# First projection of a fused two-layer transformer: queries and keys from three one-pass products of high and low parts, and ten slots of weighed values in place of eleven

## The chip, the cores and the metric

The kernel runs on the 8 cores of one Trainium2 chip. Every core runs the same program; each computes the first attention and the first feed-forward for all tokens, and a share of what follows. The metric is the device time in microseconds (us) of the slowest core, from one execution to the next the same within some tenths of a per cent. A core has a matrix engine (TensorE, PE in the rows), a vector engine (VectorE, DVE), an activation engine (ScalarE, ACT), a general one (GpSimd, POOL) and a queue that issues transfers here (SyncE, SP). Each works through its own instructions in order and waits on semaphores for the others.

## The reference

The change lies in the first of four blocks, the attention over 4 batches of 1024 tokens of width 128, with 16 heads of width 64:

```
x = x + layernorm(attention(layernorm(x)))          # the block of this change
    q, k, v = x @ wq.T, x @ wk.T, x @ wv.T          # float32, 1024 x 1024 a batch
    q, k = rotary(q), rotary(k)
    probs = softmax(causal(q @ k.T * 64 ** -0.5))
    out = (probs @ v) @ wo.T
x = x + layernorm(ffn(layernorm(x)))                # silu(gate) * up, down
x = x + layernorm(attention_1(layernorm(x)))        # 16 heads of width 8, own tokens
x = x + layernorm(attention_and_experts(layernorm(x)))   # 4 x 4 attention, 8 experts
```

All of it is in float32.

## The kernel before

**Tiling.** Heads are worked in pairs (two heads of 64 rows fill the 128 partitions): 8 pairs a batch, 32 in all (`ALL`), numbered g. A pair's scores are computed with keys on the partitions, in 8 key tiles kt of 128, against two chunks c of 512 queries; the causal half leaves 12 units (`UNITS`). Before the scores of a pair can be exponentiated, a running maximum for each query is found in 9 visits (`VISITS`, function `max_visit`), on TensorE and VectorE.

**Precision.** Scores are already computed from high and low parts: `QH` and `QL` are the high and low part of the rotated queries, `DH` and `DL` those of the differences of keys, and each is of the type float32r, which TensorE takes in one pass. ScalarE makes the high part by a copy that rounds (`high_part`, `high_differences`), VectorE or GpSimd the low part by a subtraction (`query_low_parts`, `key_low_parts`). The projections of queries and keys, `project` (L475 to L482), are plain float32 products of a 128 x 128 block of weights and 512 tokens. A float32 product stands in the trace as two records.

**Pipeline over pairs.** While the scores of pair g are exponentiated, pair g+1 has its maxima found and pair g+2 is projected and rotated. The order on each engine is written out by hand in its function `pair` or, for VectorE, in the loop of its block. On TensorE, pair g runs: for kt = 0 to 3 the scores of tile kt+1, a visit for pair g+1, the weighing of values with tile kt, with two projections of pair g+2 (its keys) in steps 0 and 1; then the rest of the tiles with the values of g+1 and the visits of g+2; and last the first two projections (queries) of pair g+3. On VectorE, `turn` rotates each projected chunk in three steps (a product that reads the bank of PSUM and so frees it, a shuffle, a sum), between the visits' reductions. On ScalarE, `exponentials` of each unit alternate with copies out of PSUM and the high parts. `bank` names the two banks that projections, visits, values, sums and transposed tokens share; `take` makes TensorE wait until the last user has let go.

**Transfers.** SyncE's loop (L390 on) issues for each g: the sums of the softmax to rows (L362), the weights of queries and keys of pair g+3 (`load_wqk0`, L341, after the rotation of pair g+2 is done), the inverted sums out and back spread over 64 partitions (L367, L372), the value weights of g+2 (L345), and the rows of maxima of g+1 (L355), which the scores read as a fourth product (`ones_row`, `MR`).

**Output.** The weighed values of a pair are drained to a slot of `outT`, scaled by the inverse sums (`scale_out`), and when a batch's 8 are there, `project_out` multiplies them with `wo` in two halves, at the ends of two pairs of the next batch (6 such pairs in all). The next batch's tokens are normalised and turned around in the pair with g % 8 = 5 (`transposed_x`, `drain_x`), 3 times.

## Time and profile before

| | us |
|---|---|
| median of 3 executions (lowest, highest) | 1518.5 (1517.7, 1525.7) |
| the profiled execution | 1519.1 |
| its span, first to last instruction, slowest core | 1517.2 |
| spans of the eight cores | 1512.6 to 1517.2 |
| TensorE busy | 1347.5 (89%) |
| VectorE busy | 1064.3 (70%) |
| GpSimd busy | 940.8 (62%) |
| ScalarE busy | 723.3 (48%) |

Busy shares are means over stages with different limits. The first attention lasts from the start to about 1010 us and is a repeated pattern of 32 pairs; the rest follows from there. Outside the span the profiled execution has 1.9 us more. In the rows below, "f32" stands for float32 and float32r alike where the operand is float32r, so that the tile's name tells which it is: `xT` and `w` are float32, `ops` and `parts` float32r.

### The profile page before, as it was taken

To read this page: it belongs to the slowest core of one execution; us is meant where nothing else is said; L and a number is where in the kernel's file an instruction comes from. 1 tells how busy PE (TensorE), PEld (TensorE's weight loads), DVE (VectorE), ACT (ScalarE), POOL (GpSimd) and SP (SyncE) were. 2 spreads that over 40 slices of the span, in tenths; PEclk is the share of its full clock that TensorE was granted. 3 is DMA by queue.
4 is the path that set the end of the run, shared out by engine and by line. 5 is a ranking of instruction groups with operands and counts; after the bars stand their busy time and mean duration, and the time that the engine had idled before them with its cause. 6 is when DMAs were issued, how large, how long until landed. Compare 5 with 4: busy or idle time off the path is not lost. (4 is left out here: it accounts for less than half of the span.)

```text
span 1517.2 us, 27866 instructions; the slowest of 8 cores (1512.6 to 1517.2 us)
## 1 busy us (share of the span) xinstructions
PE 1347.5 (89%) x10568; PEld 795.6 (52%) x10568; DVE 1064.3 (70%) x1779; ACT 723.3 (48%) x1095; POOL 940.8 (62%) x734
## 2 busy tenths in 40 slices
PE   3699999999999999999999999999898569997396
PEld 1255555555665555665555566555565235553164
DVE  4778888888779888779888867883336575652523
ACT  1154545454445545445545444555445645665032
POOL 2178887888779888679987867998333332420000
PEclk9599999999999999999999999999998689998598
DMA  4000100010000010000010000101040000000000
GB/s 115 4 7 21 40 22 21 22 40 22 21 22 21 25 37 22 21 21 21 25 37 21 21 21 21 38 21 46 15 156 0 0 1 1 1 2 2 0 1 8
DMA packets 19973, 36.38 MB, mean 24 GB/s; under 512 B 3904, under 2 KB 13824, under 8 KB 19456
## 3 DMA queue, kind: packets, MB, share of 16 engines
q1 hardware_dynamic: 19840, 34.59, 8.2%
q8 instruction: 85, 1.39, 0.4%
q14 instruction: 48, 0.39, 0.1%
HBM read 33.50 MB, written 0.52 MB: 22 GB/s over the span
## 5 line engine op out<-in xcount | busy, mean ns | idle before, releaser
L1391 POOL TENSOR_TENSOR area<-area 128x640 f32<-128x640 f32 (+5 forms) x256 | 334.0, 1332 | 3.2 <-ACT area L1086 3.1
L1598 DVE TENSOR_REDUCE mxs<-ms 128x2 f32<-128x1024 f32 (+3 forms) x283 | 237.0, 866 | 75.8 <-PE ms L510 70.3
L545 PE MATMUL st<-ops 64*128 64x512 f32 (+3 forms) x2304 | 276.8, 357 | 13.5 <-ACT area L1086 9.8
L1086 ACT ACTIVATE area<-st 128x1024 f32<-128x1024 f32 (+3 forms) x256 | 197.8, 806 | 185.5 <-PE st L545 102.6
L545 PEld LDWEIGHTS st<-ops 64*128 64x128 f32 x2304 | 197.2, 185 | 136.1 <-issue 109.8
L1508 DVE TENSOR_TENSOR extra<-ms,area 128x1024 f32<-128x1024 f32 x128 | 153.7, 1221 | 68.8 <-PE ms L481 67.9
L571 PE MATMUL av<-area 128*64 128x512 f32 (+3 forms) x1024 | 198.0, 501 | 0.0
L1391 POOL TENSOR_TENSOR area<-area,p_more 128x768 f32<-128x768 f32 (+3 forms) x128 | 173.7, 1377 | 3.3 <-ACT p_more L1086 3.3
L1343 POOL TENSOR_TENSOR rstd<-var,neghalf 128x4 f32<-128x4 f32 (+3 forms) x29 | 33.8, 1164 | 197.6 <-DVE var L1525 181.5
L1006 ACT ACTIVATE ops<-area 128x1024 fp32r<-128x1024 f32 x96 | 101.5, 1057 | 107.4 <-DVE area L1508 77.4
L1598 DVE TENSOR_REDUCE mxs<-st 128x2 f32<-128x1024 f32 (+2 forms) x101 | 121.2, 1204 | 39.1 <-PE st L502 22.8
L481 PE MATMUL ms<-xT,w 128*128 128x512 f32 x256 | 141.1, 658 | 3.3 <-ACT xT L1006 1.7
L1086 ACT ACTIVATE p_more<-st 128x1024 f32<-128x1024 f32 (+2 forms) x128 | 98.9, 806 | 86.2 <-PE st L545 47.6
L502 PE MATMUL ms<-ops 64*128 64x512 f32 (+1 forms) x566 | 111.0, 407 | 16.1 <-ACT area L1006 7.0
L1508 DVE TENSOR_TENSOR area<-extra 128x512 f32<-128x512 f32 x128 | 113.8, 892 | 4.2
L1837 DVE TENSOR_REDUCE mxs<-ms 128x1 f32<-128x512 f32 x128 | 85.4, 688 | 39.3 <-PE ms L842 38.9
L1006 ACT ACTIVATE area<-ms 128x512 f32<-128x512 f32 (+1 forms) x99 | 59.0, 597 | 111.0 <-PE ms L585 77.9
L571 PE MATMUL av<-p_more,area 128*64 128x512 f32 (+3 forms) x512 | 100.2, 498 | 0.0
L1463 POOL TENSOR_TENSOR parts<-parts,area 128x512 fp32r<-128x512 f32 x32 | 40.7, 1277 | 91.1 <-ACT area L1227 90.7
L1562 DVE STREAM_SHUFFLE extra<-extra 128x512 f32<-128x512 f32 x128 | 94.0, 737 | 0.0
L571 PEld LDWEIGHTS av<-area 128*64 128x64 f32 x1024 | 60.8, 136 | 51.2 <-issue 35.0
L1374 POOL TENSOR_TENSOR ops<-area,ops 128x1024 fp32r<-128x1024 f32 x32 | 84.8, 2651 | 2.5 <-ACT ops L1006 2.5
(202 smaller groups left out, 2357.3 us busy)
## 6 DMA issues: line engine op xcount, KB each, us to landing
area<-inverse SPq DMA_DIRECT2D x64, 256.0 KB, 3.9
area<-wmoe SPq DMA_DIRECT2D x8, 514.0 KB, 13.0
w<-wl SPq DMA_DIRECT2D x32, 128.0 KB, 2.1
w<-wl SPq DMA_DIRECT2D x32, 64.0 KB, 1.9
rows<-area SPq DMA_DIRECT2D x128, 2.0 KB
area<-late SPq DMA_DIRECT2D x1, 1622.5 KB, 8.7
x_all<-x_in SPq DMA_DIRECT2D x1, 1536.0 KB, 13.9
area<-rope SPq DMA_DIRECT2D x1, 1024.0 KB, 10.7
```

The source lines that it names most:

```text
L481: nc.tensor.matmul(take(j % 2), w0[:, kind, :], xT[:, batch_of(g) % 2, c * CH:(c + 1) * CH], start=True, stop=True).then_inc(full_dve, 1)
L502: last[h] = nc.tensor.matmul(to[:, h, off:off + width], QH[u][r, i * P:(i + 1) * P], KH[g % 2][r, c * CH:c * CH + width], start=True, stop ...
L545: last[h] = nc.tensor.matmul(st_pair[c][:, h, a - c * CH:CH], k[r], q[r, a:z], start=(kt == 0 and n == 0), stop=(n == len(products) - 1), ...
L571: mm = nc.tensor.matmul(av[h * C0:(h + 1) * C0, a:z], v0[:, g % 2, kt, h * C0:(h + 1) * C0], p0[(TILES * g + kt) % SPARE][:, h, a:z], star ...
L1006: return nc.scalar.activation(dst, src, ACT.Copy)
L1086: nc.scalar.activation(p0[(TILES * g + kt) % SPARE][:, :, a:z], st_pair[c][:, :, a - c * CH:CH], ACT.Exp, scale=SCALE0).then_inc(exps, 1)
L1374: nc.gpsimd.tensor_tensor(DL[g % 2], dk, DH[g % 2].bitcast(F32), ALU.subtract).then_inc(klo_done, 1)
L1391: done = nc.gpsimd.tensor_tensor(total[:, cols], total[:, cols], this[:, cols], ALU.add)
L1508: return nc.vector.tensor_tensor(dst, a, b, op)
L1562: nc.vector.stream_shuffle(turned[:, j % 2, 1], turned[:, j % 2, 1], SWAP).then_inc(dve_own, own.up())
L1598: last = nc.vector.tensor_reduce(columns[:, c if i >= 4 else 2, :, i], source[:, :, off:off + width], AX.X, ALU.max)
L1837: nc.vector.tensor_reduce(mx[:, c, column:column + 1], source, AX.X, ALU.max).then_inc(m_free, 1)
```

## The change

Tokens and weights are split into high and low parts, and each projection of queries or keys is the sum of three one-pass products: high weights with high tokens, high weights with low tokens, low weights with high tokens. The values are projected as before, in float32.

- Weights: the load goes to `raw_weights`, a part of the area of the spread inverse sums. ScalarE copies it to `WH` (`high_weights`, new), VectorE subtracts to `WL` (`low_weights`, new). TensorE waits for `wl_ready`.
- Tokens: ScalarE copies each half out of PSUM twice, to `xT` for the values and to `XH`; VectorE subtracts to `XL` (`low_tokens`, new), and TensorE gets the banks back only then.
- Since raw weights and inverse sums share memory, the load of weights waits for a scaling, the spreading of inverses waits for `wl_ready`, and the drain of the sums, which also moved there, waits for the scaling.
- `outT` has ten slots in place of eleven. `XL` takes the room; the halves of the output projection, their drain, normalising and adding move one pair ahead (g % 8 = 0 and 1 where it was 1 and 2).

```diff
@@ SyncE
             def load_wqk0(g):
-                sp.dma_start(w0[:, 0:2].rearrange("p k c -> p (k c)"), wl0[g % PAIRS][:, 0:2 * P]).then_inc(
+                if g > 4:
+                    sp.wait_ge(scaled, g - 4)
+                sp.dma_start(raw_weights, wl0[g % PAIRS][:, 0:2 * P]).then_inc(
                     wqk0_loaded, DMAS)
...
                 if g > 0:
                     sp.wait_ge(scaled, g)
+                sp.wait_ge(wl_ready, min(g + 5, ALL))
                 sp.wait_ge(inv_stored, DMAS * (g + 1))
@@ TensorE
                 if j == 0:
-                    pe.wait_ge(wqk0_loaded, DMAS * (g + 1))
-                    pe.wait_ge(xT_ready, 2 * (batch_of(g) + 1))
-                nc.tensor.matmul(take(j % 2), w0[:, kind, :], xT[:, batch_of(g) % 2, c * CH:(c + 1) * CH],
-                                 start=True, stop=True).then_inc(full_dve, 1)
+                    pe.wait_ge(wl_ready, g + 1)
+                    pe.wait_ge(xl_ready, 2 * (batch_of(g) + 1))
+                to, cols = take(j % 2), slice(c * CH, (c + 1) * CH)
+                for n, (w, x) in enumerate(((WH, XH), (WH, XL), (WL, XH))):
+                    mm = nc.tensor.matmul(to, w[:, kind, :], x[:, cols], start=(n == 0), stop=(n == 2))
+                mm.then_inc(full_dve, 1)
...
-                if g > PAIRS and g % PAIRS in (1, 2):
-                    project_out(batch_of(g) - 1, g % PAIRS - 1)
+                if g >= PAIRS and g % PAIRS in (0, 1):
+                    project_out(batch_of(g) - 1, g % PAIRS)
@@ ScalarE
+            def high_weights(g):
+                act.wait_ge(wqk0_loaded, DMAS * (g + 1))
+                copy(WH.rearrange("p k c -> p (k c)"), raw_weights).then_inc(wh_ready, 1)
...
                 if g > 0:
-                    act.wait_ge(sums_loaded, 4 * DMAS * g)
+                    act.wait_ge(scaled, g)
                 copy(sums, bank[1]).then_inc(sums_ready, 1)
...
                     copy(xT[:, b % 2, half * CH:(half + 1) * CH], bank[half]).then_inc(
                         xT_ready if (b, half) != (B, 1) else turned_done, 1)
+                    if b < B:
+                        copy(XH[:, half * CH:(half + 1) * CH], bank[half]).then_inc(xh_ready, 1)
...
                     if (kt, c) == (3, 0) and g + 2 < ALL:
                         high_part(g + 2, 1)
+                    if (kt, c) == (3, 0) and g + 3 < ALL:
+                        high_weights(g + 3)
                     if (kt, c) == (4, 1):
                         drain_av(g, 0)
@@ VectorE
+            def low_weights(g):
+                dve.wait_ge(wh_ready, g + 1)
+                low, high_part = (w.rearrange("p k c -> p (k c)") for w in (WL, WH))
+                tt(low, raw_weights, high_part.bitcast(F32), ALU.subtract).then_inc(wl_ready, 1)
+
+            def low_tokens(b):
+                for half in range(2):
+                    cols = slice(half * CH, (half + 1) * CH)
+                    dve.wait_ge(xh_ready, 2 * b + half + 1)
+                    tt(XL[:, cols], bank[half], XH[:, cols].bitcast(F32), ALU.subtract).then_inc(xl_ready, 1)
...
                 if g > 0:
                     invert_sums(g - 1)
+                if g % PAIRS == PAIRS - 3 and batch_of(g) + 1 < B:
+                    low_tokens(batch_of(g) + 1)
                 visits(g + 1, 8)
                 visits(g + 2, 0)
                 if g + 2 < ALL:
                     query_low_parts(g + 2)
+                if g + 3 < ALL:
+                    low_weights(g + 3)
```

ScalarE's queue at the end of key tile 3 of an ordinary pair, before: the exponentials of unit (3, 0), the high part of the keys, the exponentials of tile 4, the drain of the weighed values (`area<-av`).

```order
L1086 ACTIVATE area<-st 128x2x128 [waits weighed,added,st_full1,st_full0]
L1006 ACTIVATE ops<-area 128x1024 [waits rope_done]
L1086 ACTIVATE p_more<-st 128x2x512 [waits weighed,added,st_full1,st_full0]
L1006 ACTIVATE area<-av 128x512 [waits av_full]
L1086 ACTIVATE area<-st 128x2x384 [waits weighed,added,st_full1,st_full0]
```

The same place after the change; `halves` holds the high and low parts of the weights, and `area` the raw ones.

```order
L1106 ACTIVATE p_more<-st 128x2x128 [waits weighed,added,st_full1,st_full0]
L1020 ACTIVATE ops<-area 128x1024 [waits rope_done]
L1020 ACTIVATE halves<-area 128x256 [waits wqk0_loaded]
L1106 ACTIVATE area<-st 128x2x512 [waits weighed,added,st_full1,st_full0]
L1020 ACTIVATE area<-av 128x512 [waits av_full]
```

A copy that waits for the weights' load now stands between the high part of the keys and the exponentials of tile 4.

SyncE's queue from the weights' load to the rows of maxima, before:

```order
L341 DMA w<-wl 128x256 [waits rope_done]
L367 DMA inverse<-rows 16x128 [waits inv_ready]
L372 DMA area<-inverse 64x1024 [waits inv_stored,scaled]
L372 DMA area<-inverse 64x1024
L345 DMA w<-wl 128x128 [waits values_ready]
L355 DMA ops<-mrows 1x8x128 [waits rows_ready]
```

And after:

```order
L352 DMA area<-wl 128x256 [waits scaled,rope_done]
L378 DMA inverse<-rows 16x128 [waits inv_ready]
L384 DMA area<-inverse 64x1024 [waits inv_stored,wl_ready,scaled]
L384 DMA area<-inverse 64x1024
L356 DMA w<-wl 128x128 [waits values_ready]
L366 DMA ops<-mrows 1x8x128 [waits rows_ready]
```

The order is the same; the load keeps its wait for the rotation (`rope_done`) and the spreading of inverses gains one for the low weights.

VectorE's queue in a pair in which the next batch's tokens are split (g % 8 = 5), after; L1646 inverts the sums, `mxs` are the maxima.

```order
L1533 TENSOR_TENSOR area<-extra 128x512 [waits dve_own]
L1646 RECIPROCAL rows<-rows 16x128 [waits inv_stored,sums_loaded]
L1533 TENSOR_TENSOR tokens_low<-ms,ops 128x512 [waits xh_ready] x2
L1634 TENSOR_REDUCE mxs<-ms 128x2 [waits max_full1,max_full0]
L1634 TENSOR_REDUCE mxs<-ms 128x2
L1640 TENSOR_REDUCE mxs<-mxs 128x2x4 [waits max_free]
L1634 TENSOR_REDUCE mxs<-st 128x2 [waits max_full1,max_full0,rows_ready]
L1533 TENSOR_TENSOR ops<-area,ops 128x1024 [waits hi_done]
L1533 TENSOR_TENSOR halves<-area,halves 128x256 [waits wh_ready]
```

The rows with `tokens_low` and `halves` are new; the others stood in this order before. The row with `halves` stands there in every pair that has a load.

## Rows read from the trace of the kernel before

**Rows 1.** Busy time of each engine (count), in 300 us of the attention.
```profile
core 7: us, PE busy (x) PEld busy (x) DVE busy (x) ACT busy (x) POOL busy (x), PEclk, DMA share, GB/s
400.00:700.00 300.00, 293.76 (x2484) 175.93 (x2486) 246.03 (x348) 150.58 (x222) 244.90 (x186) 1.00 0.10 26
```

**Rows 2.** Timeline of SyncE's issues: start us, us, line, transfer, count.
```profile
589.43 0.33 SPq L341 DMA_DIRECT2D w<-wl  x1
...
619.61 0.34 SPq L341 DMA_DIRECT2D w<-wl  x1
...
622.18 1.13 SPq L372 DMA_DIRECT2D area<-inverse  x2
625.50 0.35 SPq L345 DMA_DIRECT2D w<-wl  x1
625.89 1.42 SPq L355 DMA_DIRECT2D ops<-mrows  x2
```

**Rows 3.** Timeline of TensorE in one pair, idle before in brackets.
```profile
602.19 1.98 PE L481 MATMUL ms<-xT,w 128*128 128x512 f32 x4
...
604.11 1.49 PE L545 MATMUL st<-ops 64*128 64x512 f32 x12
...
605.86 0.49 PE L502 MATMUL ms<-ops 64*128 64x512 f32 x2 [0.15 <-DVE extra L1508]
...
609.45 1.12 PE L481 MATMUL ms<-xT,w 128*128 128x512 f32 x2
...
610.50 1.31 PE L545 MATMUL st<-ops 64*128 64x512 f32 x12
...
622.07 0.69 PE L545 MATMUL st<-ops 64*128 64x384 f32 x6
...
630.17 0.44 PE L545 MATMUL st<-ops,ones_row 64*128 64x512 f32 x2
```

**Rows 4.** Timeline of TensorE in the second attention, one-pass products.
```profile
1344.53 0.63 PE L862 MATMUL st<-parts 128*128 128x512 f32 x2
1344.99 0.40 PE L842 MATMUL ms<-parts 128*128 128x512 f32 x1
```

**Rows 5.** Timeline of ScalarE in the same pair as group 3.
```profile
598.70 0.39 ACT L1086 ACTIVATE area<-st 128x256 f32<-128x256 f32 x1 [2.15 <-PE st L553]
...
619.61 1.06 ACT L1006 ACTIVATE ops<-area 128x1024 fp32r<-128x1024 f32 x1 [1.93 <-DVE area L1508]
620.58 1.01 ACT L1086 ACTIVATE p_more<-st 128x1024 f32<-128x1024 f32 x1
```

**Rows 6.** Line L341, 25 loads from 211.7 to 979.3 us.
```profile
DMA to landing us min/median/max: 1.9/2.1/3.1
```

**Rows 7.** Timeline of VectorE in that pair.
```profile
610.61 1.22 DVE L1508 TENSOR_TENSOR extra<-ms,area 128x1024 f32<-128x1024 f32 x1 [0.93 <-PE ms L481]
...
614.01 1.47 DVE L1508 TENSOR_TENSOR area<-extra 128x512 f32<-128x512 f32 x1
...
617.69 1.29 DVE L1598 TENSOR_REDUCE mxs<-ms 128x2 f32<-128x512 f32 x2 [0.27 <-PE ms L510]
618.90 0.68 DVE L1508 TENSOR_TENSOR area<-extra 128x512 f32<-128x512 f32 x1
...
625.62 1.23 DVE L1598 TENSOR_REDUCE mxs<-st 128x2 f32<-128x1024 f32 x1 [0.81 <-PE st L510]
...
630.79 1.85 DVE L1508 TENSOR_TENSOR area<-area 128x1024 f32<-128x1024 f32 x1
```

**Rows 8.** Timeline of a pair that turns the next batch's tokens.
```profile
242.05 1.09 ACT L1006 ACTIVATE xT<-ms 128x512 f32<-128x512 f32 x2 [2.10 <-PE ms L472]
...
243.28 0.44 PE L502 MATMUL ms<-ops 64*128 64x384 f32 x2
...
245.56 0.69 PE L545 MATMUL st<-ops 64*128 64x384 f32 x6
```

**Rows 9.** Timeline, TensorE's first projections at the start.
```profile
18.66 6.20 PE L481 MATMUL ms<-xT,w 128*128 128x512 f32 x8 [1.73 <-ACT xT L1006]
```

More of the change, by code:

```diff
@@ L177, in block_program @@
             p_more = first.enter_context(nc.sbuf_tensor("p_more", [P, 2, 2, T], F32))
+            first.enter_context(nc.sbuf_tensor("area_below_weights", [P, 13312], F32))
+            halves = first.enter_context(nc.sbuf_tensor("halves", [P, 4, P], F32R))
+            first.enter_context(nc.sbuf_tensor("area_below_tokens", [P, SLOTS * T], F32))
+            XL = first.enter_context(nc.sbuf_tensor("tokens_low", [P, T], F32R))
         parts = sb("parts", [P, 16, T], F32R)
@@ L209, in block_program @@
         inv = cut(12288, T)
-        sums = cut(13312, CH)
+        sums, raw_weights = inv[:, 0:CH], inv[:, CH:CH + 2 * P]
         outT = cut(13824, SLOTS * T).rearrange("p (k t) -> p k t", k=SLOTS)
@@ L469, in transposed_x @@
                 for half in range(2):
-                    to = take(half, by=(xT_ready, 2 * b + half + 1) if (b, half) != (B, 1) else (turned_done, 1))
+                    to = take(half, by=((xl_ready, 2 * b + half + 1) if b < B else (turned_done, 1) if half else (xT_ready, 2 * B + 1)))
                     for i in range(4):
@@ L490, in values @@
                                               xT[:, batch_of(g) % 2, (4 * k + i) * P:(4 * k + i + 1) * P],
-                                              w0[:, 2, :], start=True, stop=True)
+                                              w0[:], start=True, stop=True)
                     mm.then_inc(full_act, 1)
@@ L566, in weigh @@
                         pe.wait_ge(av_free, 2 * (g - 1) + c + 1)
-                    if c == 0 and g > PAIRS and g % PAIRS in (2, 3):
-                        pe.wait_ge(out_drained, 2 * (batch_of(g) - 1) + g % PAIRS - 1)
+                    if c == 0 and g > PAIRS and g % PAIRS in (1, 2):
+                        pe.wait_ge(out_drained, 2 * (batch_of(g) - 1) + g % PAIRS)
                 last = kt == z // P - 1
@@ L593, in project_out @@
                 if b < B - 1:
-                    pe.wait_ge(av_free, 2 * (PAIRS * (b + 1) + half + 1) + 1)
-                    pe.wait_ge(rows_ready, PAIRS * (b + 1) + half + 3)
+                    pe.wait_ge(av_free, 2 * (PAIRS * (b + 1) + half) + 1)
+                    pe.wait_ge(rows_ready, PAIRS * (b + 1) + half + 2)
                     to = half1[0]
@@ L1093, in pair @@
                         drain_av(g - 1, 1)
-                    if (kt, c) == (0, 0) and g > PAIRS and g % PAIRS in (2, 3):
-                        drain_out(batch_of(g) - 1, g % PAIRS - 2)
+                    if (kt, c) == (0, 0) and g > PAIRS and g % PAIRS in (1, 2):
+                        drain_out(batch_of(g) - 1, g % PAIRS - 1)
                     if (kt, c) == (1, 0) and g > 0:
@@ L1099, in pair @@
                         high_part(g + 2, 0)
-                    if (kt, c) == (1, 0) and g > PAIRS and g % PAIRS in (3, 4):
-                        normalise_out(batch_of(g) - 1, g % PAIRS - 3)
+                    if (kt, c) == (1, 0) and g > PAIRS and g % PAIRS in (2, 3):
+                        normalise_out(batch_of(g) - 1, g % PAIRS - 2)
                     if (kt, c) == (1, 0) and g % PAIRS == PAIRS - 3 and batch_of(g) + 1 < B:
@@ L1413, in _ @@
             for g in range(ALL):
-                if g > PAIRS and g % PAIRS in (4, 5):
-                    add_out(batch_of(g) - 1, g % PAIRS - 4)
+                if g > PAIRS and g % PAIRS in (3, 4):
+                    add_out(batch_of(g) - 1, g % PAIRS - 3)
                 for kt in range(1, TILES):
@@ L1424, in _ @@
                     key_low_parts(g + 2)
-                if g > PAIRS and g % PAIRS in (2, 3):
+                if g > PAIRS and g % PAIRS in (1, 2):
                     roots_and_shifts(4)
@@ L1661, in _ @@
             for g in range(ALL - 1):
-                half_out = g > PAIRS and g % PAIRS in (2, 3)
+                half_out = g > PAIRS and g % PAIRS in (1, 2)
                 next_tokens = g % PAIRS == PAIRS - 4 and batch_of(g) + 1 < B or g == ALL - 2
@@ L1682, in _ @@
                     query_low_parts(g + 2)
+                if g + 3 < ALL:
+                    low_weights(g + 3)
                 if half_out:
-                    half = g % PAIRS - 2
+                    half = g % PAIRS - 1
                     dve.wait_ge(out_drained, 2 * (batch_of(g) - 1) + half + 1)
```

23 lines of the change are left out of this document (16 added, 7 removed).

## The prediction

> **What bounds the kernel now.** I read the stages first, then one head pair on each queue. In the middle of the attention TensorE is busy for 293.8 of 300 us, at a granted clock of 1.00, the upper of its two levels, while VectorE has 246 and ScalarE 151 us [rows 1]. So a pair is paced by TensorE, and what is taken from its queue counts, unless another queue is late in its place. The period of a pair is 619.61 - 589.43 = 30.2 us [rows 2].
>
> Two places inside a pair are tight. At 605.86 TensorE waits 0.15 us for VectorE to read the two banks of the first projections [rows 3]. The other place is at 622.07, where the scores of key tile 5 begin [rows 3]. They need the exponentials of tile 4, which start at 620.58, last 1.01 us and end at 621.59, 0.5 us before TensorE asks [rows 5]. Those exponentials stand on ScalarE behind the high part of the keys, which starts when VectorE has finished the rotation at 619.58 (618.90 + 0.68) [rows 5, 7]. SyncE issues the load of the next weights at that same moment, 619.61 [rows 2], and until now nobody was in a hurry for them. I call that moment t; the scores of tile 5 start at t + 2.46.
>
> **What TensorE saves.** Two projections from one wait take 604.11 - 602.19 = 1.92 us, one takes 610.50 - 609.45 = 1.05; so one costs 0.87 us of streaming and each group 0.18 us of start [rows 3]. Two one-pass products of the same 128 x 512 shape last 0.63 us where one lasts 0.40, so each further product costs 0.23 us [rows 4]. Three with a start are 3 x 0.235 + 0.18 = 0.89 us: 0.16 us less for a lone projection, 0.33 us for the two together, 0.65 us a pair of heads. The last column written is also 0.16 us earlier. The Trainium skill, "FP8 and Floating Point Precision", "TensorE Precision Notes", says that true FP32 takes four passes through the array; three passes of four would save 0.87 / 4 = 0.22 us each, 0.87 us a pair. The trace agrees with the four passes only roughly, since a single product costs 0.23 and not 0.22 us; by the rule the sum below would end about 5 us lower.
>
> **What ScalarE now waits for.** The high part of the weights is copied right behind the high part of the keys and ahead of the exponentials of tile 4, and it waits for the load. The load keeps its wait for the rotation, so it is still issued at t. It lands 2.1 us later (1.9 to 3.1 over 25 loads) [rows 6], when the key copy, 1.06 us, has long ended [rows 5]. Then comes the copy of 128 x 256, which I put at the 0.39 us of an exponential of that size, then the exponentials, 1.01 us [rows 5], and 0.1 us for the two hand-overs: t + 2.1 + 0.39 + 1.01 + 0.1 = t + 3.6. That is 1.14 us later than t + 2.46. Behind the waiting copy stand the exponentials and the drain of the weighed values, and TensorE waits for the former, with the values, the maxima and the next scores queued behind.
>
> **Does the pair still close in 30.2 us?** The circle is now: scores of tile 5, TensorE's work to the third projection, VectorE's rotation to t, the load, the copy, the exponentials, scores of tile 5 again. On it only part of the 0.65 us counts. The first two projections give 0.16, not 0.33, because at 605.86 TensorE already waits for VectorE, which works through two products from the first bank on [rows 3]. The third gives its 0.16 to a VectorE that idles before it (0.93 us ahead of 610.61), but the sum at 614.01 lasts 1.47 us against 0.68 for one of its shape at 618.90; it seems held by GpSimd, whose start hangs on the sums and not on the projection, so that this gain is lost [rows 7]. The fourth comes back through the visit of the maxima, for which VectorE waited 0.27 us at 617.69: I take 0.2 [rows 7]. Together 0.36. Net per pair: 1.14 - 0.36 = 0.78 us longer. TensorE will then idle about 1.1 us at the scores of tile 5. It holds for the 29 pairs that load weights for a later one: 22.6 us.
>
> **The rest.** Behind the six pairs with an output projection, TensorE is no longer waiting at the first place, so they gain the other 0.16: -1.0 us. At the three changes of batch the high part of the tokens adds two ScalarE copies, 0.55 us each (1.09 us for two), and the low part two VectorE sums of 0.7 us behind the second; TensorE may not use the banks before. The visit at 243.28 then moves to about 245.2, since the copies run from 242.05 to 244.3 and the last sum ends at 245.0; scores at 245.56 move by 1.9 us, 1.6 us after savings, 0.8 more than in an ordinary pair: +2.4 us [rows 8]. At the start the tokens are ready about 2.3 us later, by two copies, one weight copy and two sums, while eight records of four projections take 6.20 us at 18.66 [rows 9], where three quarters of the streaming is left; between -2 and +3, I take +0.5. The last pair's projections give -0.3. Sum: 22.6 - 1.0 + 2.4 + 0.5 - 0.3 = 24.2 us.
>
> **Edits at no cost.** The low part of the weights on VectorE, about 0.4 us, follows just ahead of the visit at 625.62, where VectorE has 0.81 us to spare [rows 7]; without that cover it would cost 0.4 us a pair. The spreading of the inverse sums now waits for it, and moves from 622.18 to about 625.2; its second load then lands 4 us after 625.8, at 629.8, ahead of the scaling at 630.79, itself 1 us later than before [rows 2, 7]. Behind it on SyncE stand the value weights (625.50) and the rows of maxima (625.89) [rows 2]; both wait for TensorE's late products anyway, so they move by the same 1 us as their reader at 630.17 [rows 3]. The drain of the sums waits for the scaling of the pair before, over since long. Ten slots in place of eleven move the output projections one pair ahead; the scaling they need then ends some 1 us before they start. The wait of the weights' load for the scaling is met long before.
>
> **Rivals.** First, faster: the load's landing is hidden, because ScalarE reaches the copy late or the landing is shorter than the row says. Then the 0.65 us of 30 pairs are TensorE's, -19.5, with +2.9 for the changes of batch and the start: 1502. For it speaks that TensorE is the bound; against it that ScalarE waits 1.93 us for the rotation ahead of 619.61 in every pair, so it stands ready at t [rows 5]. It decides at a landing of 2.1 - 0.78 = 1.3 us, under the least of 25. Second, the same: the landing takes 1.9 and TensorE's saving counts in full, 0.94 - 0.65 = +0.3 us a pair, 29 times, and the rest +1: about 1528 at the upper end, and within 0.5% only if 0.1 us more is found. Third, much slower: the rows of maxima come too late. They are 4 KB each, but on the same queues behind 512 KB of inverses; if VectorE's low part is held by GpSimd as the sum at 614.01 was (0.8 us more), the inverses start at 626.0 and their data and the rows behind land at 631 or later, against a reader at 631.2. It costs from there up to 1 us a pair: 1543 + 29 = 1572. The Trainium skill, "GPSIMD Engine Reference", "1. Specifications", says that VectorE instructions with two SBUF inputs contend with GpSimd; the new one has two such inputs, and the 1.47 us of the sum at 614.01 agree. Fourth, the change doesn't take hold as three products of one pass: if each record cost the 0.43 us of a half projection, a projection would be 1.29 + 0.18 us and every pair over 1 us longer again, 1580; the 0.63 us of two products speak against it [rows 4].
>
> **The numbers.** The profiled execution took 1519.1 us, 1.9 more than its span of 1517.2, and 0.6 more than the median of the runs, 1518.5. So 1517.2 + 1.9 + 24.2 - 0.6 = 1542.7; I say 1542.5. The forecast has 0.72. Its own bounds: a landing of 1.9, 0.05 us less per product and all of the fourth projection give +0.4 us a pair, 1531; a mean landing of 2.6, half way to the longest, gives +1.3, 1558. The faster rival has 0.12, the same 0.07, the third 0.07 and the fourth 0.02. The range leaves out most of the faster rival and of the last two: 1516 to 1560. About 0.5%, 7.6 us, is what a measurement of this kernel can tell from no change. Faster by over that: 0.12; within it: 0.09; slower: 0.79.
>
> **What would show it.** In the profile after: projections as three records about 0.23 us apart; a new ScalarE row, 128 x 256, with 1 us of idle ahead of it, released by the weights' load; the exponentials of tile 4 starting near t + 2.5 instead of t + 0.97; the scores of tile 5 with some 1.1 us of TensorE idle ahead, released by them; t to t near 31.0 us; TensorE's busy share of the middle down from 98 to about 93%. The prediction is wrong if t to t is under 30.2, or if the idle stands at the product with the rows of maxima instead.

## The result, and the profile after

| | before | after |
|---|---|---|
| executions, us | 1517.7, 1518.5, 1525.7 | 1592.4, 1597.9, 1604.4 |
| the profiled execution, us | 1519.1 | 1592.4 |
| its span, slowest core | 1517.2 | 1590.5 |

The median of these three after is 1597.9 us against a forecast of 1542.5; a fourth execution took 1635.4 us, with one die slower than the other, and with it the median is 1601.2, but like all such executions it is left out of every figure below. The changed kernel takes 1.0516 times as long, with an interval of 1.0452 to 1.0581. The sign was right; the size was wrong by a factor of more than three: 73.3 us more on core 7, where 24.2 was forecast. What I show of after is core 7, the slowest, as before.

First the middle of the attention (columns as in [rows 1]).

```profile
400.00:700.00 300.00, 274.51 (x2340) 167.80 (x2341) 253.25 (x333) 145.62 (x216) 225.32 (x176) 1.00 0.09 23
```

TensorE went from 293.8 to 274.5 us of 300: it now waits for 8.5% of the time. SyncE's issues of one ordinary pair come next (they answer to [rows 2]).

```profile
596.81 0.33 SPq L352 DMA_DIRECT2D area<-wl  x1
...
604.14 1.12 SPq L384 DMA_DIRECT2D area<-inverse  x2
605.31 0.57 SPq L356 DMA_DIRECT2D w<-wl  x1
605.92 1.41 SPq L366 DMA_DIRECT2D ops<-mrows  x2
...
628.94 0.34 SPq L352 DMA_DIRECT2D area<-wl  x1
```

From load to load it is 32.1 us, where 31.0 was forecast. The spreading of the inverses is issued at t + 7.3 (604.14 - 596.81), not at t + 5.6, and the rows of maxima stand right behind it. ScalarE and TensorE in the same pair (they answer to [rows 5] and [rows 3]):

```profile
596.81 1.06 ACT L1020 ACTIVATE ops<-area 128x1024 fp32r<-128x1024 f32 x1 [2.24 <-DVE area L1533]
598.89 0.42 ACT L1020 ACTIVATE halves<-area 128x256 fp32r<-128x256 f32 x1 [1.02 <-DMA area<-wl]
599.21 1.01 ACT L1106 ACTIVATE area<-st 128x1024 f32<-128x1024 f32 x1
```

```profile
600.27 0.80 PE L559 MATMUL st<-ops 64*128 64x384 f32 x6 [0.83 <-ACT area L1106]
...
609.43 0.50 PE L559 MATMUL st<-ops,ones_row 64*128 64x512 f32 x2 [0.74 <-DMA ops<-mrows]
...
611.69 0.50 PE L495 MATMUL ms<-ops,halves 128*128 128x512 f32 x1
612.02 0.39 PE L495 MATMUL ms<-tokens_low,halves 128*128 128x512 f32 x1
612.25 0.62 PE L495 MATMUL ms<-ops,halves 128*128 128x512 f32 x2
612.72 0.40 PE L495 MATMUL ms<-tokens_low,halves 128*128 128x512 f32 x1
612.95 0.40 PE L495 MATMUL ms<-ops,halves 128*128 128x512 f32 x1
613.28 1.49 PE L559 MATMUL st<-ops 64*128 64x512 f32 x12
...
615.19 0.50 PE L516 MATMUL ms<-ops 64*128 64x512 f32 x2 [0.32 <-DVE extra L1533]
```

The first line is the wait that was forecast: the scores of tile 5 at t + 3.46, behind the copy that waits 1.02 us for the load. The second is the one that was not: TensorE stands idle a second time in the same pair, 0.74 us, at the product with the rows of maxima. It starts at t + 12.6, before at t + 10.6 [rows 2, 3]. Two projections take 1.59 us in place of 1.92. VectorE and GpSimd between the two waits:

```profile
600.75 1.91 DVE L1533 TENSOR_TENSOR ops<-area,ops 128x1024 fp32r<-128x1024 f32 x1
602.58 1.49 DVE L1533 TENSOR_TENSOR halves<-area,halves 128x256 fp32r<-128x256 f32 x1
604.00 1.21 DVE L1634 TENSOR_REDUCE mxs<-st 128x2 f32<-128x1024 f32 x1
```

```profile
600.30 3.49 POOL L1416 TENSOR_TENSOR area<-area 128x512 f32<-128x512 f32 x2 [0.59 <-ACT area L1106]
603.75 2.15 POOL L1416 TENSOR_TENSOR area<-area,p_more 128x384 f32<-128x384 f32 x2
```

The low part of the weights, 128 x 256, takes 1.49 us and ends at 604.07, 0.3 us behind the GpSimd sum that ends at 603.79; the low part of the queries ahead of it takes 1.91. Over 200 to 1000 us, the waits of TensorE (us in total, times, longest):

```profile
PE st L559 <- DMA ops<-mrows: 20.9, 22, 1.5
PE ms L516 <- DVE extra L1533: 20.6, 40, 2.4
PE st L559 <- ACT area L1106: 14.9, 23, 1.4
PE st L559 <- ACT p_more L1106: 7.6, 12, 0.9
```

**The loss by place.** VectorE inverts the sums once in a pair (`invert_sums`), within 0.1 us of t; from one such start to the next gives 31 intervals, of which 28 end by about 1010 us in the kernel before. What follows is read from these starts in the two traces. Against before, on core 7, the nine plain intervals in which the load, and nothing of a batch change or an output projection, stands differ by a median of 2.00 us. Inside one: t to the scores of tile 5 went from 2.46 to 3.5 us (+1.05), from there to the first projection +1.1, from the first to the third projection -0.18, from there to t 0.0. Twenty-eight times 2.0 are 56. Over that, the three batch changes (two intervals each) have 5.3 us, the twelve intervals around the output projections 6.8, the nine plain ones 4.1, and the rest 1.1; together the 73.3.

Part of these surpluses is TensorE's clock. Before, it stays at the upper level (2.4 GHz) in all cores through these intervals; after, it falls to the lower (1.2 GHz) four times on core 7. Three windows around such places (the granted clock is the third figure from the end):

```profile
288.00:303.00 15.00, 13.33 (x101) 8.53 (x101) 10.62 (x9) 7.58 (x12) 13.38 (x11) 0.89 0.17 41
320.00:335.00 15.00, 12.21 (x99) 7.30 (x95) 12.04 (x11) 7.04 (x11) 14.27 (x13) 0.90 0.19 48
355.00:370.00 15.00, 12.76 (x102) 7.74 (x98) 11.26 (x11) 8.07 (x12) 14.45 (x12) 0.89 0.18 43
```

The plain interval with the second of them is 4.3 us longer than before, not 2.0. TensorE had been idle three times in the ten microseconds ahead of the first fall, but never long: 0.78, 0.36 and 1.01 us, at 288.29, 295.74 and 297.72. Ahead of the next two its waits were of the same size, 1.1 us at most; ahead of the fourth, at 728 us, there was one of 2.39 us.

### The profile page after: what moved, and what is told of

Its sections match the earlier page's. It is cut to its first block and busy times, and to the rows that moved or that the text cites. A ratio compares the mean times of both kernels' runs of the same rounds, so it can differ in the third digit from the quotient of the medians.

```text
span 1590.5 us, 28230 instructions; the slowest of 8 cores (1575.7 to 1590.5 us)
## 1 busy us (share of the span) xinstructions
PE 1351.3 (85%) x10696; PEld 816.2 (51%) x10696; DVE 1149.0 (72%) x1819; ACT 746.8 (47%) x1135; POOL 942.7 (59%) x734
## 5 line engine op out<-in xcount | busy, mean ns | idle before, releaser
L559 PE MATMUL st<-ops 64*128 64x512 f32 (+3 forms) x2304 | 280.7, 362 | 33.2 <-ACT area L1106 23.6
L559 PEld LDWEIGHTS st<-ops 64*128 64x128 f32 x2304 | 192.8, 186 | 132.5 <-issue 74.6
L1416 POOL TENSOR_TENSOR area<-area,p_more 128x768 f32<-128x768 f32 (+3 forms) x128 | 170.5, 1351 | 9.6 <-ACT p_more L1106 9.6
L1368 POOL TENSOR_TENSOR rstd<-var,neghalf 128x4 f32<-128x4 f32 (+3 forms) x29 | 42.4, 1461 | 196.0 <-DVE var L1550 179.4
L1533 DVE TENSOR_TENSOR area<-extra 128x512 f32<-128x512 f32 x128 | 118.3, 927 | 4.2
L495 PE MATMUL ms<-ops,halves 128*128 128x512 f32 x256 | 109.6, 450 | 5.5 <-DVE halves L1533 5.4
L1409 POOL COPY area<-area 128x128 f32<-128x128 f32 x42 | 12.7, 302 | 151.4 <-ACT area L1020 140.5
## 6 DMA issues: line engine op xcount, KB each, us to landing
area<-wmoe SPq DMA_DIRECT2D x8, 514.0 KB, 10.4
```

The source lines that it names most:

```text
L495: mm = nc.tensor.matmul(to, w[:, kind, :], x[:, cols], start=(n == 0), stop=(n == 2))
L559: last[h] = nc.tensor.matmul(st_pair[c][:, h, a - c * CH:CH], k[r], q[r, a:z], start=(kt == 0 and n == 0), stop=(n == len(products) - 1), ...
L1368: nc.gpsimd.tensor_tensor(rstd[:, 0:n], var[:, 0:n], neghalf[:].broadcast_to([P, n]), ALU.pow).then_inc(rstd_ready, 1)
L1416: done = nc.gpsimd.tensor_tensor(total[:, cols], total[:, cols], this[:, cols], ALU.add)
L1533: return nc.vector.tensor_tensor(dst, a, b, op)
```

## The experiments

All compare with runs of the kernel before on the same chip. The summary first: intervals of core 7 against before (median of the nine plain ones; sum of the six at batch changes; sum of the twelve around output projections), the time at the lower clock in these 27, and the ratio to the runs of before.

| | median us | ratio, interval | plain | batch | output | low clock, us |
|---|---|---|---|---|---|---|
| after | 1597.9 | 1.0516 [1.0452, 1.0581] | +2.00 | +17.3 | +30.8 | 14 |
| e1 before, late exponentials | 1558.2 | 1.0248 [1.0199, 1.0297] | +0.79 | +10.7 | +19.5 | 14 |
| e2 before, late inverses | 1620.8 | (2 runs) | +3.59 | +20.1 | +40.3 | 72 |
| e3 own memory | 1570.1 | 1.0319 [1.0281, 1.0358] | +0.87 | +16.8 | +21.0 | 17 |
| e4 early load | 1580.8 | 1.0397 [1.0365, 1.0428] | +1.49 | +18.1 | +24.4 | 34 |
| e5 both | 1542.7 | 1.0157 [1.0143, 1.0170] | -0.17 | +13.4 | +12.9 | 17 |
| e6 e5, copy later | 1542.5 | 1.0184 [1.0140, 1.0228] | -0.17 | +14.9 | +14.0 | 24 |
| e7 short GpSimd sums | 1557.1 | 1.0254 [1.0240, 1.0268] | +1.29 | +13.2 | +12.5 | 7 |
| e8 e5, one product | 1544.0 | 1.0174 [1.0160, 1.0188] | -0.44 | +17.9 | +8.8 | 55 |
| e9 e5, banks first | 1538.9 | 1.0139 [1.0121, 1.0158] | -0.14 | +13.9 | +4.9 | 3 |
| e10 e9, tokens from xT | 1532.4 | 1.0103 [1.0081, 1.0125] | -0.14 | +10.4 | +5.0 | 0 |
| e11 e10, parts later | 1534.1 | 1.0104 [1.0089, 1.0120] | -0.19 | +10.4 | +2.8 | 0 |
| e12 before, output earlier | 1519.3 | 1.0008 [0.9983, 1.0033] | 0.00 | 0.0 | +0.4 | 0 |
| e13 e11, banks first | 1529.4 | 1.0095 [1.0059, 1.0132] | -0.17 | +10.4 | +2.9 | 0 |

**e1: the kernel before, and ScalarE waits for the load.**

```diff
                     if (kt, c) == (3, 0) and g + 2 < ALL:
                         high_part(g + 2, 1)
+                    if (kt, c) == (3, 0) and g + 3 < ALL:
+                        act.wait_ge(wqk0_loaded, DMAS * (g + 4))
```

> The kernel before, with one wait added: ScalarE waits for the next weights' load between the high part of the keys and the exponentials of tile 4, as it does after the change, but copies nothing. Theory A (the load's landing is on the path through ScalarE): the scores of tile 5 start at t + 2.1 + 1.0 + 0.1 = t + 3.2 instead of t + 2.46, TensorE idles 0.75 us a pair there, 29 pairs: +22 us, 1540; if the granted clock falls behind that idle time, more. Rival (TensorE has slack there, or the load lands before it is looked for): within 3 us of before.

It took 1556 to 1560 us. ScalarE and TensorE in one of its pairs:

```profile
610.06 1.02 ACT L1086 ACTIVATE area<-st 128x1024 f32<-128x1024 f32 x1 [1.03 <-DMA w<-wl]
```

```profile
611.14 0.79 PE L545 MATMUL st<-ops 64*128 64x384 f32 x6 [0.54 <-ACT area L1086]
```

The wait for the load is 1.03 us, and a plain pair is 0.79 us longer, close to the 0.75 of the expectation. But the whole is 38 us on core 7, not 22. The surplus is in six intervals of +2.4 to +4.3 and one of +1.9, beside batch changes and outputs, and the lower clock stands in four of them; how the rest of the surplus arises I did not separate.

**e2: the kernel before, and the spreading of the inverses held back.**

```diff
                 if g > 0:
                     sp.wait_ge(scaled, g)
+                if g + 3 < ALL:
+                    sp.wait_ge(max_free, visits_before(g + 3, 1) + 1)
```

> The kernel before, with the spreading of the inverse sums held back until VectorE has read the second visit of pair g+2, about t + 7.3, where the changed kernel issues it. Theory B (the rows of maxima stand behind the inverses on SyncE and on the transfer queues, and TensorE waits for them): in the changed kernel the product that reads them starts 5.3 us after the inverses' issue, so here near t + 12.6 instead of t + 10.56: +2 us a pair, +58 us, 1577, with an idle time of TensorE released by that transfer. Rival (only the load on ScalarE matters): within 3 us of before.

Two runs took 1619 and 1623 us. Waits of 200 to 1000 us on core 7:

```profile
PEld st L547 <- DMA ops<-mrows: 53.5, 23, 2.7
PE st L547 <- DMA ops<-mrows: 43.5, 23, 2.3
```

The late spreading alone, with float32 projections and nothing on ScalarE, makes the rows of maxima late, the wait that the forecast had only as a rival. The median is more than the +2 us a pair expected because of the clock: the two plain intervals without a stretch at the lower level have +2.0 and +2.3 us, as expected, and the seven with one 3.6 to 4.3.

**e3: the changed kernel with the raw weights in memory of their own,** so that the load no longer waits for a scaling, nor the spreading for the low part (the lines that place the memory are left out).

```diff
-        sums, raw_weights = inv[:, 0:CH], inv[:, CH:CH + 2 * P]
+        sums, raw_weights = inv[:, 0:CH], w0[:, 0:2].rearrange("p k c -> p (k c)")
...
-                if g > 4:
-                    sp.wait_ge(scaled, g - 4)
...
-                sp.wait_ge(wl_ready, min(g + 5, ALL))
```

> The changed kernel, but the raw weights have memory of their own (the 1 KB a partition that the change had freed), so the spreading of the inverses does not wait for the low weights, nor the load for the scaling. All of the arithmetic as in the changed kernel. Theory B: the inverses are issued again near t + 2.6 and TensorE no longer waits for the rows of maxima; what stays is the load on ScalarE, +0.85 us a pair, 25 us, with the changes of batch 1546 to 1550. Rival (the 2 us a pair all come from the load on ScalarE or from VectorE's longer work): within 10 us of the changed kernel, 1590 or more.

A plain pair goes from +2.00 to +0.87, as expected. The spreading is issued at t + 2.4 again, as in the kernel before, the wait for the rows of maxima is gone, and that for the load stays: the scores of tile 5 still start at t + 3.4. The whole is 20 us above the expectation, in the batch and output intervals.

**e4: the changed kernel with the load issued early.**

```diff
-                    sp.wait_ge(rope_done, 2 * CHUNKS * (g + 3))
+                    sp.wait_ge(wl_ready, g + 3)
                     load_wqk0(g + 3)
```

> The changed kernel, but the weights' load is issued as soon as the raw weights before it have been used, some 6 us ahead of t, so that ScalarE finds them there. Theory A alone: 1 us a pair comes back, 1563. Theories A and B together: the low weights on VectorE still end near t + 7.2, since VectorE comes to them only then, so the inverses and the rows of maxima come no earlier after t; the wait moves from the scores of tile 5 to the product with the rows of maxima, which grows from 1 to 2 us, and the time stays within 10 us of the changed kernel.

It gains 0.5 us a plain pair, and at 1580.8 us the time lies between the two expectations, 1563 and within 10 us of the changed kernel. The scores of tile 5 are back at t + 2.5, 1.0 us earlier. Where the other half went, the same waits show:

```profile
PEld st L559 <- DMA ops<-mrows: 36.3, 23, 2.1
PE st L559 <- DMA ops<-mrows: 26.3, 23, 1.7
```

TensorE reaches the product with the rows of maxima earlier and waits longer there, 26.3 us in place of 20.9. In the median plain pair the product starts at t + 12.15, after at t + 12.66: it moved by 0.5 us where the scores moved by 1.0. The two waits are in series, and the second ends with a transfer that hangs on VectorE and SyncE, so that taking the first away gives back only half.

**e5: both edits.**

> The changed kernel with both edits: raw weights in memory of their own, and their load issued some 6 us ahead of t. Theories A and B together hold all of the 2 us a pair: neither wait is left, ScalarE's copy of 0.4 us just fills the slack ahead of the scores of tile 5, and a pair takes 29.9 to 30.1 us, 0.1 to 0.3 less than before; the three changes of batch cost about 3 us each as in the run with own memory, so 1519 to 1528. Rival (VectorE's longer work, low weights of 1.5 us and not 0.4, is a bound of its own): pairs of 30.5 us or more, over 1535.

The plain pair is now 30.0 us, 0.17 us shorter than before, as the first theory had it: the two waits together were all of the 2 us. Of the 0.65 us that TensorE needs less in a pair a quarter counts. But the kernel still takes 24 us more, all of it in the batch and output intervals; that time lies in the second theory's range, though not its pairs of 30.5 us. VectorE, GpSimd and TensorE where the second half of an output is normalised:

```profile
421.35 3.48 DVE L1530 TENSOR_TENSOR area<-area 128x1024 f32<-128x1024 f32 x1
424.75 2.34 DVE L1530 TENSOR_TENSOR extra<-ms,area 128x1024 f32<-128x1024 f32 x2
```

```profile
421.36 2.39 POOL L1396 TENSOR_TENSOR ops<-area,ops 128x1024 fp32r<-128x1024 f32 x1
```

```profile
427.24 0.50 PE L513 MATMUL ms<-ops 64*128 64x512 f32 x2 [2.55 <-DVE extra L1530]
```

VectorE has no gap of more than 0.1 us from 411.4 to 430 us. Its scaling starts within 0.02 us of GpSimd's low part of the keys, and takes 3.48 us; the banks of the first projections are emptied behind it, and TensorE waits 2.55 us. In the kernel before, the scaling of that pair started 0.43 us ahead of GpSimd and took 1.55, while GpSimd's took 3.37 in place of 2.39:

```profile
449.63 1.55 DVE L1508 TENSOR_TENSOR area<-area 128x1024 f32<-128x1024 f32 x1
```

```profile
450.06 3.37 POOL L1374 TENSOR_TENSOR ops<-area,ops 128x1024 fp32r<-128x1024 f32 x1
```

One of the two works at its own pace, and the other pays. All nine such pairs of the kernel before on core 7 look like this one (VectorE 0.42 to 0.43 us ahead, 1.55 to 1.56 us for it, 3.34 to 3.39 for GpSimd). Where the recorded starts lie 0.01 or 0.02 us apart, as at 421.35, VectorE pays although its record is the earlier; so close together, the recorded starts don't tell which of the two came first.

**e6: e5 with the high part of the weights made behind the drain of the values.**

> As the run before it, and ScalarE copies the high weights behind the exponentials of tile 4 and the drain of the weighed values, where it idled 0.9 us in the kernel before. If the copy of 0.4 us ahead of the exponentials is still on TensorE's path, a pair gets up to 0.3 us shorter than in the run with both edits, -8 us: 1512 to 1520. If TensorE or VectorE sets the pair there, within 3 us of that run.

Its median is 1542.5 us, and the plain pair is the same: no gain over e5, the second of the two expectations.

**e7: the changed kernel with GpSimd's sums over keys cut to one column** from key tile 2 on, so that most of the softmax sums is left out.

```diff
-                    cols = slice(kt * P, T)
+                    cols = slice(kt * P, kt * P + 1)
```

> The changed kernel, but GpSimd adds only one column of the exponentials from key tile 2 on, so the sums of the softmax are left out in large part and GpSimd is mostly idle. If GpSimd's work is what stretches VectorE's sums of two inputs in SBUF: the low weights (128 x 256) take 0.4 to 0.5 us instead of 1.49, the low queries (128 x 1024) 1.2 instead of 1.9, the inverses are issued near t + 5.6 instead of t + 7.3, the rows of maxima are there in time, and what is left is the load on ScalarE: below +1 us a pair, 1530 to 1550. If the low weights are slow by themselves (the written type, the two tiles), they stay at 1.4 us or more and the time stays above 1575.

VectorE by form, 200 to 1000 us (busy us, mean ns), after and then e7:

```profile
L1533 DVE TENSOR_TENSOR ops<-area,ops 128x1024 fp32r<-128x1024 f32 x23 | 41.0, 1783 | 0.0
L1533 DVE TENSOR_TENSOR halves<-area,halves 128x256 fp32r<-128x256 f32 x23 | 33.5, 1456 | 0.0
```

```profile
L1533 DVE TENSOR_TENSOR area<-area 128x1024 f32<-128x1024 f32 x25 | 59.4, 2375 | 0.0
L1533 DVE TENSOR_TENSOR ops<-area,ops 128x1024 fp32r<-128x1024 f32 x24 | 29.2, 1215 | 0.0
L1533 DVE TENSOR_TENSOR halves<-area,halves 128x256 fp32r<-128x256 f32 x24 | 10.0, 418 | 0.0
```

This is the direct test of the low part's price. With little of GpSimd beside it, it takes 0.42 us, just what the forecast had, against 1.46; and the inverses are issued at t + 5.55, just where the forecast had them:

```profile
345.70 0.33 SPq L352 DMA_DIRECT2D area<-wl  x1
...
351.25 2.01 SPq L384 DMA_DIRECT2D area<-inverse  x2
```

The waits of TensorE for the rows of maxima fall from 20.9 us to 0.4:

```profile
PE st L559 <- DMA ops<-mrows: 0.4, 1, 0.4
```

A plain pair is at +1.29, above the +1 of the expectation, and the time, 1557.1 us, is above its 1550. Against e3, which has the wait for the load and not the other either, that is 0.42 us more; 0.34 of it arises between the first and the third projection, where the scaling takes 3.03 us (median of the nine pairs) in place of 1.56. There GpSimd's low part of the keys starts 0.43 us ahead of it (357.57 and 358.01 in the pair shown): with its sums cut, GpSimd is in VectorE's way at the scaling instead.

**e8: e5 with only the product of the two high parts** (two of the three left out).

> The run with both edits, but each projection of queries and keys is only the product of the high parts: the two low products are left out, while the low parts are still made. TensorE has 8 products of 0.235 us less a pair, 1.9 us. If TensorE sets the pair there, most of it comes back: 1.2 to 1.9 us a pair, 35 to 55 us below the run with both edits. If VectorE's chain sets it at the first and third projection, only 0.5 to 1.0 us a pair, 15 to 29 us.

TensorE has 1.9 us less to do in every pair than in e5, and the time is the same; both expectations had at least 15 us less. The six plain intervals without a fall of the clock are 0.26 to 0.46 us shorter (-0.43 to -0.63 against -0.17), but 55 us run at the lower level, against 17 in e5. Work taken from TensorE is worth at most a quarter of itself here and brings the clock down: TensorE is not the bound.

**e9: e5, and in the pairs with normalising the banks are emptied ahead of the scaling.**

```diff
+                if half_out or next_tokens:
+                    turn(g + 3, (0, 0), (0, 1))
                 if g > 0:
                     scale_out(g - 1)
-                turn(g + 3, (0, 0), (0, 1))
+                if not (half_out or next_tokens):
+                    turn(g + 3, (0, 0), (0, 1))
```

> The kernel with the weights' own memory and the early load (1542.7 us), and one exchange in VectorE's queue: in the 9 pairs where VectorE also has means and variances to work out, the two products that empty the banks of the first projections stand ahead of the scaling of the weighed values, instead of behind it. Theory A, which the trace of that kernel suggests: what is left of its 24 us is mostly not spread over the pairs but lies in those where VectorE's queue is without a gap (the scaling took 3.48 us at 421.35 beside GpSimd's low parts of keys, and TensorE idled 2.6 us for the banks behind it, at 424.7 to 427.2, after which the granted clock fell). Then the intervals from load to load of 32.6 (first of a change of batch) and 34.0 us (end of the second output projection) fall to about 30.2 and 31, and the kernel takes 1542.7 - 3 x (2.4 + 3) = 1526 us, 1521 to 1531. Theory B, the loss hangs on the total work that VectorE has in these pairs and not on the place of the scaling: what is taken from one place comes back at the next, 1538 to 1545.

At the outputs 8 of 12.9 us are gone, 2.2 to 3.5 at each of three, the clock's fall among it; at the batch changes nothing. So 1538.9 us, in the second theory's range: the place of the scaling mattered in three pairs and not in the others.

**e10: e9, and the parts of the tokens made from the copy in `xT`** (the low part is shown; the high part likewise, and TensorE gets each bank back after one copy).

```diff
-                    tt(XL[:, cols], bank[half], XH[:, cols].bitcast(F32), ALU.subtract).then_inc(xl_ready, 1)
+                    tt(XL[:, cols], xT[:, b % 2, cols], XH[:, cols].bitcast(F32), ALU.subtract).then_inc(xl_ready, 1)
```

> The kernel of the exchange, and the high and low parts of the tokens taken from the copy in xT instead of the banks of PSUM, so that TensorE gets each bank back after one copy, as in the kernel before. If the second copy and VectorE's subtraction at the change of batch cost through the banks (TensorE waited 1.5 us for tokens_low, an interval of 32.95 against 31.17 us in the kernel before), it gives 1.5 to 1.8 us at each of three changes, 5 us in all, and something at the start: 1520 to 1522 us where the exchange alone gives 1526. If they cost through the queues of ScalarE and VectorE, under 1 us in all.

The second interval of a batch change falls from +1.5 to +1.0, 1.5 us in all, less than expected (one of the three stood at +3.6 in e9, with a stretch at the lower clock that is gone too): the low part of the tokens now has both inputs outside of PSUM and takes 1.27 us where from the banks it took 0.69. With no stretch at the lower clock on any core in these intervals, the kernel comes to 1532.4.

**e11: e10 with both parts of the weights later.**

> The kernel of the run before, and the parts of the weights made later: the high part behind the drain of the weighed values, so that it no longer stands ahead of the exponentials of tile 4, and the low part two visits later in VectorE's queue. If the low part (1.5 us beside GpSimd) is what holds the visits and through them the pair (TensorE waits 0.3 us twice for maxima behind it), an ordinary pair gets 0.2 to 0.5 us shorter than its 30.0 us, 5 to 12 us in all, and this kernel takes 1508 to 1515 us, less than the kernel before. If VectorE's total work or the first projections' banks set the pair, it makes no difference within 2 us, and if the low part now delays the last visits and the scaling, it is some us slower.

No difference, within 2 us; the first interval of a batch change gains what the second loses.

**e12: the kernel before with the output projections one pair earlier.**

> The kernel before, float32 projections and all, with the one edit that the output projections, their drain, normalising and adding stand one pair of heads earlier (eleven slots kept, so nothing else changes). The prediction took this move as free: 1518 us, the intervals of 36.8 us at pairs 9 and 10 instead of 10 and 11, and none in 12 above 30.4. Rival: the move costs by itself, because VectorE's statistics and ScalarE's normalising meet other work there; in the best version of the changed kernel the four intervals around the output come to 1.2 us more than in four plain ones plus the two outputs of before, 1.7 us a batch, which would be 1523 to 1525 here.

The move is free, as the forecast had it: its 27 intervals of the table's three columns come to 0.4 us in all.

**e13: e11, and the banks first in the pair that turns the tokens too.**

> The version with the weights' parts later (1534.1 us), and the products that empty the banks of the first projections ahead of the scaling in the pair that turns the next batch's tokens as well, where the scaling took 3.37 us at 257.38 and TensorE waited 1.5 us for the banks behind it. If what is left at a change of batch, 3.5 us in two intervals, is this queue on VectorE, it takes 1.2 to 1.5 us from each of three: 1530 us, with the second interval at 32.4 instead of 33.9. If it is the copies on ScalarE (exponentials of tile 4 behind four copies), nothing changes: 1533 to 1535.

The 1529.4 us are what the first expectation had, but not by its mechanism: the second interval is still 33.7 us, where 32.4 was expected. The wait for the banks there went from 1.5 to 0.3 us, and a new one stands 3.7 us later, for a visit's maxima behind the scaling.

```profile
260.92 0.50 PE L513 MATMUL ms<-ops 64*128 64x512 f32 x2 [0.32 <-DVE extra L1532]
...
264.64 1.07 PE L596 MATMUL ms<-area,ones 128*32 128x512 f32 x8 [1.25 <-DVE mxs L1633]
```

What the exchange takes from one wait comes back at the next. The rival, the copies on ScalarE, is smaller but not excluded: in this second interval TensorE waits 2.5 us for VectorE in four waits of over 0.2 us, where the kernel before has none, and 0.7 us for ScalarE, where it has 0.4. None of the versions is faster than the kernel before.

## Why the prediction was wrong

**What bounds the kernel: right, but not the last word.** TensorE set the pair before. After the change its waits for the load and for the rows of maxima set it, and with these gone e8 shows that TensorE still does not: 1.9 us less of its work gave 0.5 us at most.

**What TensorE saves: right in size.** Two projections 1.59 us, a lone one 0.90 (618.77 to 619.67), products 0.23 us apart; first to third projection -0.18 against -0.16 forecast. The 0.2 us of the fourth was not there: the sum ahead of it now takes 1.66 us (at 591.05 and 623.18) in place of 1.47 [rows 7], and the third projection to t is unchanged.

**What ScalarE waits for: right.** Exponentials of tile 4 at t + 2.40 (forecast about 2.5), scores at t + 3.46 to 3.5 (3.6), TensorE idle 0.83 us there (1.1). e3, with this wait and without the other, has +0.87 us a plain pair, forecast 0.78. That e1 has +0.79 is not the same sum: it has neither the copy nor TensorE's savings.

**Edits at no cost: here it failed.** The step said that VectorE's low part takes "about 0.4 us" and that the rows of maxima "move by the same 1 us as their reader", so that the sum had no term for either. The low part takes 1.46 us, and the low queries ahead of it 0.46 more than before (1.783 against 1.324 in the mean). So the spreading goes out 1.7 us later than forecast, the rows of maxima behind it too, and their reader waits. That is the third rival, given 0.07, priced at up to 1 us a pair; it came in every pair and cost 1.1. With 29 x 2.0 = 58 us in place of 22.6 the sum would have given 1578, against 1592.4 in the profiled run. The evidence was on the page: the sum of 1.47 against 0.68 us [rows 7] was called "held by GpSimd", and the new subtraction was then priced in the sum by size alone. e2 shows the wait from lateness alone, e3 removes it alone, and e7 restores the 0.42 us and t + 5.55.

The Trainium skill, "SBUF — State Buffer", "SBUF: two separate sides", says that VectorE and GpSimd share one pair of ports as an exclusive lock: a VectorE instruction with two SBUF inputs and a GpSimd one that reads SBUF take turns by whole instructions, and the one that starts first has it. The rows agree: the low part takes 1.46 us or, with GpSimd's sums cut, 0.42, and ends 0.3 us behind the GpSimd sum beside it; the scaling takes 1.55 us where it starts 0.43 us ahead, and 3.48 where it ends 1.1 us behind GpSimd's instruction. Only the recorded starts at 421.35 don't show the order, as said under e5.

**The rest.** The earlier output is free (e12); ten slots in place of eleven were tested by no run alone. The start, taken at +0.5 us, came out 0.5 us shorter (the first inversion of sums starts at 120.7 in place of 121.2 us). The batch changes: forecast 0.8 us each beyond a plain pair, measured 1.8. With the pair-wise waits gone they still cost 3.5 us each (e10, e11, e13), and most of what TensorE waits there is for VectorE, whose queue has the tokens' low part, the statistics and the weights' low part one behind the other. I had costed each new VectorE operation at the place where it stands, and never summed VectorE's queue over these two intervals, in which it was already busy for 27.8 of 30.4 and 25.8 of 31.2 us. The outputs, where -1.0 was forecast, lost 6.8 us beyond plain pairs; two stretches at the lower clock are some 4 of them, and e9 shows the place of the scaling as another part.

**The clock.** No term of the sum had it. With short waits of TensorE spread over a pair there are stretches at 1.2 GHz that the kernel before does not have there; the four on core 7, at 1.7 to 2.3 us each against like intervals without one, are some 8 of the 73 us. In e2 core 7 is at that level for 72 us of its intervals.

**What stays open.** Of the last 11 to 16 us (e10, e11, e13), the batch changes hold 10.4 on core 7. Other cores are slower than core 7 at the end, by 7.6 us in e11 (core 4, 1531.2 against 1523.6), in stages that the change does not touch. The trace shows a lower granted clock there, 0.74 on core 5 (and on core 4) against 0.86 on core 7:

```profile
1200.00:1300.00 100.00, 81.19 (x467) 45.59 (x468) 66.01 (x132) 47.90 (x73) 30.56 (x24) 0.74 0.00 1
```

```profile
1200.00:1300.00 100.00, 78.20 (x507) 44.05 (x508) 66.15 (x132) 51.91 (x79) 33.27 (x26) 0.86 0.00 1
```

Why it is lower on these cores stays open.

## What to carry to other kernels

Price a new VectorE instruction with two inputs in SBUF by the longest its like takes beside GpSimd in that stretch, not by its size; then follow what waits behind it through SyncE's queue to the next reader. Removing work from the engine that sets the pace pays only until the next queue sets it: sum the next one over its fullest pair, here VectorE's at the batch change, before counting a gain. And where TensorE waited little before, new short waits can cost twice, as idle time and through its clock.

## What was not expected of the hardware

- A 128 x 256 subtraction on VectorE takes 0.42 us with little of GpSimd beside it and 1.46 beside its sums; a 128 x 1024 scaling takes 1.2 to 3.5 us, by what GpSimd does beside it.
- The transfer of the value weights, 64 KB, is issued right behind the 512 KB of inverses after the change. It lands 3.8 us after its issue (median of 23), where the kernel before, with 2.2 us between the two on the queue [rows 2], had a median of 2.0. The row is that of after.

```profile
DMA to landing us min/median/max: 3.6/3.8/4.4
```

- Three of the four falls of TensorE's granted clock on core 7 after the change came behind waits of 1.1 us at most; others came behind a longer one (2.39 us after, 1.8 to 1.9 us in e1). In e8, with less work in each pair, TensorE was at the lower level for 55 us of core 7's intervals, against 17 in e5, and on the other cores for 38 to 55 against 14 to 24.
